# First attention of an eight-core kernel: split rows of a head laid in one half of the rows, in two slots, and the halves of TensorE interleaved

### What is the reference?

```python
qkv = x @ qkv_w.T + qkv_b
qkv = qkv.reshape(B, N, 3, H, D).transpose(2, 0, 3, 1, 4)
q, k, v = (qkv[0], qkv[1], qkv[2])
...
attn = jnp.einsum('bhnd,bhmd->bhnm', q, k) * scale
attn = jax.nn.softmax(attn, axis=-1)
out = jnp.einsum('bhnm,bhmd->bhnd', attn, v)
```

### Which lines change?

The rows of a head now lie in one half of the 128 rows: the first 64 of its 96 rows in slot 0 or 1, the other 32 and the two rows of the maximum in slot 2 or 3 of the same half. A score is a body over 64 rows and a tail over 34, which adds to the same bank. The step's order becomes: body in one half, one half of a maximum pair in the other, tail, body in the other half, the other half of the maximum pair, tail; the heads come in the order 0, 2, 1, 3. Fewer rows are filled with constants ahead of the stage. Banks, the amount of work of ScalarE and VectorE, and the value products stay.

```diff
@@ -117,7 +117,7 @@
                 if c < 3:
                     load_query_stack(sp, first["QS"][c], QKS, 0, c, sem(f"b_q_loaded{c}"))
 
-            sp.wait_ge(rows_set, 5)
+            sp.wait_ge(rows_set, 2)
             for n in range(T + 4):
                 if n < T and n % 2:
                     sp.wait_ge(v_taken, n + 1)
@@ -148,13 +148,9 @@
                 nc.gpsimd.tensor_tensor(part(n, LO), REST[n % 2][:, :, :], part(n, MID), ALU.subtract).then_inc(lo_ready, 1)
 
             pool.wait_ge(vst_set, 2)
-            for i in range(3):
-                pool.memset(first["QS"][i][0:32, 2:4, :], 0.0).then_inc(rows_set, 1)
-            pool.wait_ge(rows_set, 3)
-            pool.memset(key_stack[0:32, 2:4, :], 1.0).then_inc(rows_set, 1)
-            pool.wait_ge(rows_set, 4)
-            pool.memset(key_stack[SROWS:SROWS + 2, 0:2, :], 1.0).then_inc(rows_set, 1)
-            pool.wait_ge(rows_set, 5)
+            for e in range(2):
+                pool.memset(key_stack[max_rows(e), 2:4, :], 1.0).then_inc(rows_set, 1)
+            pool.wait_ge(rows_set, 2)
             pool.wait_ge(tables_loaded, 16 * N_TABLES)
             for n in range(T + 4):
                 if n < T:
@@ -309,6 +305,13 @@
 
 
 STACK_LOADS = len(SPLIT_Q) // 2
+TAIL_ROWS = SROWS - HALF + 2
+
+
+def max_rows(e, parts=slice(0, 2)):
+
+    row = HALF * e + SROWS - HALF
+    return slice(row + parts.start, row + parts.stop)
 
 
 def stack_parts(scratch, split, heads, cols):
@@ -318,10 +321,10 @@
     return [(DP * i, scratch[first:first + 2, :, cols].rearrange("s (d h) t -> (s d) h t", h=H)[:, heads, :]) for i, first in enumerate(pairs)]
 
 
-def stack_rows(row, high):
-
-    base = 0 if not high else HALF if row < HALF else -HALF // 2
-    return slice(base + row, base + row + DP)
+def stack_place(row, high):
+
+    half, at = divmod(row, HALF)
+    return slice(HALF * high + at, HALF * high + at + DP), slice(2 * half, 2 * half + 2)
 
 
 def half_heads(quad, high):
@@ -333,21 +336,23 @@
 
     for high in range(2):
         for row, src in stack_parts(QKS[1], SPLIT_K, half_heads(quad, high), cols):
-            eng.dma_start(KS[stack_rows(row, high), 2 * high:2 * high + 2, cols], src).then_inc(loaded, 16)
+            rows, at = stack_place(row, high)
+            eng.dma_start(KS[rows, at, cols], src).then_inc(loaded, 16)
 
 
 def load_query_stack(eng, QS, QKS, quad, I, loaded):
 
     for high in range(2):
         for row, src in stack_parts(QKS[0], SPLIT_Q, half_heads(quad, high), slice(I * BLK, (I + 1) * BLK)):
-            eng.dma_start(QS[stack_rows(row, high), 2 * high:2 * high + 2, :], src).then_inc(loaded, 16)
-
-
-def max_products(nc, bank, QS, KS, t, p, chunk):
-
-    for e in range(2):
-        rows, h = slice(HALF * e, HALF * e + HALF), p + 2 * e
-        ins = nc.tensor.matmul(bank[:, e, :], QS[rows, h, t * P:(t + 1) * P], KS[rows, h, chunk * BLK:(chunk + 1) * BLK],
+            rows, at = stack_place(row, high)
+            eng.dma_start(QS[rows, at, :], src).then_inc(loaded, 16)
+
+
+def max_products(nc, bank, QS, KS, t, p, chunk, halves=(0, 1)):
+
+    for e in halves:
+        rows = slice(HALF * e, HALF * e + HALF)
+        ins = nc.tensor.matmul(bank[:, e, :], QS[rows, p, t * P:(t + 1) * P], KS[rows, p, chunk * BLK:(chunk + 1) * BLK],
                                start=True, stop=True, tile_position=(HALF * e, 0))
     return ins
 
@@ -393,11 +398,12 @@
     extra = lambda s: ([("o", s // TILES - 1)] if s >= TILES and s % TILES == 3 else []) + \
                       ([("m", s // TILES + 1)] if s // TILES + 1 < NU and s % TILES == TILES - LEAD_STEPS + 1 else [])
     ring = [("m", 0)]
+    PAIRED = (0, 2, 1, 3)
     for s in range(NS):
-        ring += [(s, h) for h in range(QUAD)] + extra(s)
+        ring += [(s, h) for h in PAIRED] + extra(s)
     ring.append(("o", NU - 1))
     place = {use: i for i, use in enumerate(ring)}
-    after_unit = lambda u: place[TILES * u + TILES - 1, QUAD - 1] + 1
+    after_unit = lambda u: place[TILES * u + TILES - 1, PAIRED[-1]] + 1
 
     with ExitStack() as c:
         sb = lambda name, shape, dt=F32: c.enter_context(nc.sbuf_tensor(pre + name, shape, dt))
@@ -443,10 +449,9 @@
                 sp.wait_ge(st_taken, place["m", u] + 1)
                 for high in range(2):
                     for part in range(2):
-                        row = part if high else SROWS + part
-                        sp.dma_start(QS[u % 4][row:row + 1, 2 * high:2 * high + 2, :], MT[16 * part + 8 * high:16 * part + 8 * high + 8, :]).then_inc(m_loaded, 16)
-
-            sp.wait_ge(set_up, 3)
+                        sp.dma_start(QS[u % 4][max_rows(high, slice(part, part + 1)), 2:4, :], MT[16 * part + 8 * high:16 * part + 8 * high + 8, :]).then_inc(m_loaded, 16)
+
+            sp.wait_ge(set_up, 2)
             store_rows(0)
             for u in range(NU):
                 if u + 3 < NU:
@@ -479,12 +484,11 @@
                     pool.memset(first["QS"][i][MASK_ROW:MASK_ROW + 1, :, :], 1.0).then_inc(row_ones, 1)
                     pool.wait_ge(row_ones, i + 2)
 
-            pool.memset(QS[3][0:32, 2:4, :], 0.0).then_inc(set_up, 1)
-            pool.memset(KS[1][0:32, 2:4, :], 1.0).then_inc(set_up, 1)
-            pool.memset(KS[1][SROWS:SROWS + 2, 0:2, :], 1.0).then_inc(set_up, 1)
+            for e in range(2):
+                pool.memset(KS[1][max_rows(e), 2:4, :], 1.0).then_inc(set_up, 1)
             for done in finished:
                 pool.sem_clear(done)
-            pool.wait_ge(set_up, 3)
+            pool.wait_ge(set_up, 2)
             for u in range(NU):
                 pool.wait_ge(neg_ready, u + 1)
                 if u:
@@ -506,16 +510,18 @@
 
         @block.tensor
         def _(pe):
-            def do_item(item):
+            def do_item(item, halves=(1, 0)):
                 kind, u, t, (p, chunk) = item
                 n, pair = number[item], u // UNITS
                 bank = pS[n % S_TILES]
-                if n >= S_TILES:
+                if n >= S_TILES and halves[0] == 1:
                     pe.wait_ge(item_taken, n - S_TILES + 1)
-                if item == unit_scores(u)[0]:
+                if item == unit_scores(u)[0] and halves[0] == 1:
                     pe.wait_ge(q_loaded[u % 4], 32 * STACK_LOADS * (u // 4 + 1))
                     pe.wait_ge(k_loaded[pair % 2], 32 * STACK_LOADS * (pair // 2 + 1))
-                max_products(nc, bank, QS[u % 4], KS[pair % 2], t, p, chunk).then_inc(item_ready, 1)
+                ins = max_products(nc, bank, QS[u % 4], KS[pair % 2], t, p, chunk, halves)
+                if halves[-1] == 0:
+                    ins.then_inc(item_ready, 1)
 
 
             def free_bank(use):
@@ -539,14 +545,23 @@
                 ins.then_inc(st_ready, 1)
 
 
-            def score(s, h):
+            def score_body(s, h):
                 u, j = s // TILES, s % TILES
                 bank = free_bank((s, h))
                 if j == 0 and h == 0:
                     pe.wait_ge(m_loaded, 64 * (u + 1))
-                rows = slice(0, SROWS + 2 if h < 2 else P)
-                nc.tensor.matmul(bank[:, :], KS[u // UNITS % 2][rows, h, j * P:(j + 1) * P], QS[u % 4][rows, h, :],
-                                 start=True, stop=True).then_inc(st_ready, 1)
+                e, p = divmod(h, 2)
+                rows = slice(HALF * e, HALF * e + HALF)
+                nc.tensor.matmul(bank[:, :], KS[u // UNITS % 2][rows, p, j * P:(j + 1) * P], QS[u % 4][rows, p, :],
+                                 start=True, stop=False, tile_position=(HALF * e, 0))
+
+
+            def score_tail(s, h):
+                u, j = s // TILES, s % TILES
+                e, p = divmod(h, 2)
+                rows = slice(HALF * e, HALF * e + TAIL_ROWS)
+                nc.tensor.matmul(pST[place[s, h] % ST_BANKS][:, :], KS[u // UNITS % 2][rows, 2 + p, j * P:(j + 1) * P], QS[u % 4][rows, 2 + p, :],
+                                 start=False, stop=True, tile_position=(HALF * e, 0)).then_inc(st_ready, 1)
 
 
             def values(s):
@@ -566,17 +581,18 @@
                 do_item(item)
                 if n == last_of(0) + 2:
                     turn_max(0)
-            pe.wait_ge(set_up, 3)
+            pe.wait_ge(set_up, 2)
             for s in range(NS):
                 items = stream[s * per_step:(s + 1) * per_step]
-                score(s, 0)
-                for item in items[:1]:
-                    do_item(item)
-                score(s, 1)
-                score(s, 2)
-                for item in items[1:]:
-                    do_item(item)
-                score(s, 3)
+                for p in range(2):
+                    score_body(s, p)
+                    for item in items[p:p + 1]:
+                        do_item(item, (1,))
+                    score_tail(s, p)
+                    score_body(s, p + 2)
+                    for item in items[p:p + 1]:
+                        do_item(item, (0,))
+                    score_tail(s, p + 2)
```

(2 more changed lines are left out.)

### What does the profiler show before the change?

The page is one execution under the profiler, slowest core; times in us unless marked ns, Lnnn a source line. Parts: engine busy times, 40 slices in busy tenths (PEclk is TensorE's granted clock), DMA queues, the critical chain, the costliest instruction groups (busy, mean ns, idle before and its releaser), DMA issues. The chain is left out here.

```text
span 1283.8 us, 18310 instructions; the slowest of 8 cores (1266.2 to 1283.8 us)
## 1 busy us (share of the span) xinstructions
PE 1138.6 (89%) x6590; PEld 414.1 (32%) x6590; DVE 923.9 (72%) x1332; ACT 808.3 (63%) x1589; POOL 207.6 (16%) x450
## 2 busy tenths in 40 slices
PE   6754799999999999999999999986799579689886
PEld 3430122222222222222222222214577235355452
DVE  4999988888888888888888888403788587556212
ACT  1220377777777777777777777783454147567754
POOL 5451130000000000000000000423687110000000
PEclk9985799999999999999999999998999659799985
DMA  5355520000300000200000000002026999998400
GB/s 143 115 167 142 133 49 3 13 14 1 95 13 1 13 13 17 79 14 13 1 13 14 1 1 1 1 1 69 1 83 192 257 256 235 284 248 288 143 1 17
DMA packets 76025, 101.00 MB, mean 79 GB/s; under 512 B 7991, under 2 KB 70679, under 8 KB 74136
## 3 DMA queue, kind: packets, MB, share of 16 engines
q1 hardware_dynamic: 75678, 99.78, 28.4%
q0 software_dynamic: 256, 0.03, 0.0%
HBM read 57.28 MB, written 42.21 MB: 77 GB/s over the span
## 5 line engine op out<-in xcount | busy, mean ns | idle before, releaser
L619 ACT ACTIVATE b_PT<-b_pST 128x512 f32<-128x512 f32 x1024 | 549.6, 599 | 160.5 <-PE b_pST L548 160.5
L635 DVE TENSOR_REDUCE b_MX<-b_pS 128x2 f32<-128x1024 f32 x256 | 302.1, 1221 | 57.1 <-PE b_pS L350 57.1
L635 DVE TENSOR_REDUCE MX_first<-b_pS 128x2 f32<-128x1024 f32 x232 | 273.8, 1221 | 52.9 <-PE b_pS L350 52.9
L548 PE MATMUL b_pST<-QS_first,KS_first 98*128 98x512 bf16 (+1 forms) x768 | 266.1, 388 | 1.5 <-ACT b_PT L619 1.5
L350 PE MATMUL b_pS<-KS_first,QS_first 64*128 64x512 bf16 x720 | 144.0, 398 | 9.1 <-DVE MX_first L635 4.6
L548 PEld LDWEIGHTS b_pST<-QS_first,KS_first 98*128 98x128 bf16 (+1 forms) x768 | 58.6, 96 | 249.4 <-ACT b_PT L619 146.9
L561 PE MATMUL b_pO<-b_PT,b_V 128*32 128x512 f32 x1024 | 136.4, 605 | 0.1
L561 PE MATMUL b_pO<-b_PT,V_first 128*32 128x512 f32 x1024 | 136.4, 605 | 0.0
L492 POOL CAST b_NHI<-b_NEG 128x16 bf16<-128x16 f32 x16 | 3.1, 197 | 631.6 <-DVE b_NEG L644 588.0
L548 PE MATMUL b_pST<-b_QS,KS_first 98*128 98x512 bf16 (+1 forms) x256 | 86.0, 387 | 5.2 <-ACT b_PT L619 5.2
L1037 ACT ACTIVATE f_PT<-f_pST 128x256 f32<-128x256 f32 (+1 forms) x112 | 52.8, 477 | 50.0 <-PE f_pST L980 49.7
(11 more groups left out here) (251 smaller groups left out, 1464.7 us busy)
## 6 DMA issues: line engine op xcount, KB each, us to landing
f_REL<-PS SPq DMA_DIRECT2D x16, 512.0 KB, 9.9
QKS<-a_PARTS SPq DMA_DIRECT2D x16, 384.0 KB, 4.2
BD_first<-RS SPq DMA_DIRECT2D x8, 768.0 KB, 7.5
PS<-BD_first SPq DMA_DIRECT2D x8, 768.0 KB, 11.2
RS<-f_RB SPq DMA_DIRECT2D x12, 512.0 KB, 12.1
f_BD<-RS SPq DMA_DIRECT2D x8, 768.0 KB, 8.9
PS<-f_BD SPq DMA_DIRECT2D x8, 768.0 KB, 9.4
QS_first<-QKS SPq DMA_DIRECT2D x72, 64.0 KB, 2.1
```

The lines of the kernel that those rows point to most:

```text
L548: nc.tensor.matmul(bank[:, :], KS[u // UNITS % 2][rows, h, j * P:(j + 1) * P], QS[u % 4][rows, h, :], start=True, stop=True).then_inc(st_r ...
L619: nc.scalar.activation(PT[s % PTS][:, h, :], pST[n % ST_BANKS][:, :], ACT.Exp).then_inc(st_taken, 1)
L635: nc.vector.tensor_reduce(max_part(MX[u % 2], t, p, chunk), pS[n % S_TILES][:, :, :], AX_X, ALU.max).then_inc(item_taken, 1)
```

### How long did it take before?

| | |
|---|---|
| median of 3 runs | 1280.23 us (1278.13 to 1283.35) |
| profiled execution, span of the slowest core | 1283.8 us (cores: 1266.2 to 1283.8) |
| PE busy | 1138.6 us, 89% |
| DVE busy | 923.9 us, 72% |
| ACT busy | 808.3 us, 63% |
| scores, L548 on PE | 1024 matmuls |
| exponentials, L619 on ACT | 1024, 549.6 us, 599 ns each |
| maxima, L635 on DVE | 488, 575.9 us, 1221 ns each |
| value products, L561 on PE | 2048 recorded, 605 ns each, four heads overlapping |

### What happened to the run time?

The edit cost 2.0% of the run time.

The changed kernel takes 1307.01 us (1303.57 to 1307.09, four runs) against 1281.26 us (1278.13 to 1283.35, four runs) of the kernel before: a ratio of 1.0198, 95% interval 1.0179 to 1.0218, so 25.7 us or 2.0% slower. Of the two timings of the run with the second exponential cut, 1336.1 and 1304.17 us, the first fell where the cores of one die showed a lower granted clock (0.88 against 0.94), so the second is used.

What follows compares the result with a forecast made beforehand. TensorE, never idle at 2.82 us a step, was now to wait at the fourth score for the first score's exponential; 2.875 us a step over 256 steps gave +14 us, so 1294 us, 80% range 1262 to 1345.

Steps and rivals of the forecast that it cites:

- TensorE bound before, the other engines not: First attention, kernel before: TensorE never idles in a 2.82 us step; VectorE needs 2.36 us, ScalarE 2.16.
- Fewer changes of form, six slots of 0.22 us, loads hidden: Scores and maxima of a step: paired halves fill six slots of about 0.22 us, nearly all of one form.
- 2.42 us forecast for TensorE alone: A step if only TensorE's work counted: 6 x 0.22 + 0.10 + 1.00 = 2.42 us.
- The wait at the fourth score: Fourth score reuses the first's bank, free about 1.36 us into the step; TensorE gets there at 0.98 and stands still.
- an exposed weight load: After the wait at the fourth body: 0.10 us, making the step 2.90 us, or 2.80 if it hides.
- The sum: First attention: a step of 2.875 us instead of 2.82 over 256 steps, +14 us.
- weight loads would not hide: Rival: loads of the two halves stay exposed, slots stay 0.32 us, step 3.1 us, kernel about 1350 us; no own chance.
- the bank come free early: Rival: fourth body hardly waits, step about 2.70 us, kernel 1250 us; chance of any faster result 0.22.
- The fewer fills of constants: Fills ahead of the first attention: fewer of them, said to lie off the path; no size given.

### Why was the prediction right?

**The cause.** The kernel became 25.7 us slower (1307.01 against 1281.26 us) because TensorE now waits in every step for one of three score banks. Splitting a score into two matmuls, a body over 64 rows and a tail over 34, makes the first score ready one slot later (a slot, 0.22 us, is the time until a half can take its next matmul) and the fourth score one slot longer. The loop of first score, its exponential, fourth score (which reuses the first one's bank) and value products so rose from 2.45 to 2.885 us a step, above the 2.82 us that TensorE's own work had set. With the four banks of the maxima lent to the scores in the last 16 steps, those steps fell from 2.885 to 1.98 us and the kernel to 1292.23 us. With only the first exponential of each step cut to half of its columns (384 ns instead of 602) the kernel took 1252.18 us; with the second one cut in the same way, 1304.17 us. With the new layout of the rows but the old order of matmuls it took 1308.69 us, so the split layout brings the loss, and the interleaving makes no difference to it.

**TensorE bound before, the other engines not.** The forecast had TensorE never idle in a step of 2.82 us, against 2.36 us of VectorE and 2.16 of ScalarE. Right for the 236 steps with maxima. In the last 20, without maxima, TensorE already waited at the fourth score and a step took 2.45 us.

**Fewer changes of form, six slots of 0.22 us, loads hidden.** The forecast let the halves run side by side, so that scores and maxima fill six slots. Right: after the change the two halves start together and each takes a matmul every 0.22 us. The 2.42 us forecast for TensorE alone never shows as a step, since the loop is longer. For steps without maxima it can be checked: four slots, one change of form and the value products make 4 x 0.22 + 0.10 + 1.00 = 1.98 us, and with the maxima's banks lent to the scores such a step took 1.98 us. So TensorE needs no more than that; ScalarE, busy without a break in those steps, could hardly have gone faster either.

**The wait at the fourth score.** The forecast made the fourth score wait for the first one's exponential. Right, and the times nearly so: the first exponential was put at 0.71 us into the step and starts at 0.70; the bank was to be free for TensorE at 1.36 us and the fourth body starts at 1.36. From there to the next step 1.54 us were reckoned with an exposed weight load and 1.44 with a hidden one; 1.53 us was measured (165.00 to 166.53). The 0.09 us over the hidden case is not at the weight load of the fourth body, which starts 0.01 us ahead of it, but between the tail and the value products (0.31 us instead of 0.22), where the form changes. TensorE also stood still for longer than forecast, without effect on the step: its half was free at 0.89 us (a last matmul at 0.67 and a slot), not 0.98. So the step was 2.885 us, against 2.90 with the exposed load and the 2.875 taken as the likeliest.

**The sum.** Here a term was mis-sized: the forecast added 0.055 us (2.875 less 2.82) in each of 256 steps, +14 us, where the stage grew by 26.1 us. The last 20 steps have no maxima; they took 2.45 us before, not 2.82, and take 2.885 now. They lose 0.43 us each, 8.6 us together, which the sum did not have. The steps with maxima lose 14.6 us, and the 30 steps in which TensorE also transposes maxima or outputs about 3 us beyond that, which the sum did not have either. The 1294 us forecast was so 13 us short: it had the direction and the mechanism, but about half of the loss, and the measured time lies inside the wide range of 1262 to 1345 us.

**The rivals.** That weight loads would not hide (1350 us) did not come about: from body to tail it is 0.22 us, not 0.32. Nor did the bank come free early (1250 us): the fourth body starts 0.06 us after the recorded end of the exponential. The fewer fills of constants gained nothing, as forecast: the first exponential of the stage starts at 146.16 us, and at 145.14 before.

The PSUM bank count leaves no simple fourth bank: three for scores, four for maxima and one for the outputs are eight. The Trainium skill, "PSUM — Partial Sum Buffer", section "Terms", calls a bank "One of 8× 2 KiB sub-buffers per partition"; the kernel's own allocation agrees, and the run with seven banks for the scores could only borrow the maxima's once the maxima were done.

### What carries over to other kernels?

When a change takes work off a busy engine, reckon also the loop through its buffers: time until the first result is ready, plus its consumer, plus what follows the reuse of that buffer. A step can't be shorter than this loop, however little work is left, and splitting one matmul into two that add to the same bank lengthened it at both ends here, by 0.22 us each. A stretch of the old trace in which the busy engine has less to do (here the last 20 steps, 2.45 us) shows how long the loop already is.

### What did the runs show of the hardware?

Matmuls in different halves of TensorE's rows start out of program order. With the new layout but the order of before (heads 0 to 3, body and tail one after the other, maximum pairs whole) the kernel took 1308.69 us. In its trace a maximum matmul that stands behind a tail in the program started 0.22 us ahead of it, and the step stayed at 2.88 us, where strict order of the starts would have needed about 3.08 (an estimate: nine slots of 0.22 us, 0.10 for a change of form, 1.00 for the value products). So the starts kept program order within a half only. The Trainium skill, "TensorE: Matmul & The Clock Gate", section "The mechanism", says that matmuls start and end in program order; for starts in different halves the trace disagrees, and the measurement decides. ScalarE, which waits on one count over all scores, still took them in order: its second exponential started at 601.89, 0.59 us after the first instead of the usual 0.49, while the tail of the third head had begun 0.42 us before that of the second (601.06 and 601.48). The second exponential, in a narrower window of that trace:

```profile
601.89 0.60 ACT L635 ACTIVATE b_PT<-b_pST 128x512 f32<-128x512 f32 x1
```

So the count seems to rise in program order; how was not tried.

A change of tile form costs about 0.10 us on TensorE, matmuls of one form in one half none: before, 0.32 us from a score to a maximum pair and 0.22 us between two scores; after, 0.31 us from the last tail to the value products and 0.22 us from body to tail.
